# Moving the context maximum, its exponential and the scan of W to later places in each engine's slot

## The edit

On VectorE the maximum of the context rows is taken after the statistics of the routed layer's sum instead of ahead of the sum of the linear attention; the first two of the four statistics of the next tile's rows take a place ahead of that sum. On ScalarE the exponential of the context rows stands after the normalisation for the full attention, and the scan of W between the two halves of the normalisation for the routed layer; both stood near the slot's start. The split of the first context columns, which is done once, moves behind the maximum. The order of counts in `steps` follows.

```diff
@@ -314,7 +314,7 @@
     tbank = Banks(nc, ctx, "t", counted("t_filled", T_STAGES))
     wbank = Banks(nc, ctx, "w", counted("w_filled", W_STAGES))
 
-    steps = counted("steps", [("num", 6, 0), ("attn1", 4, 0), ("down", 5, -1), ("ln1a", 2, 1), ("scores", 1, -2),
+    steps = counted("steps", [("num", 6, 0), ("ln1a", 2, 1), ("attn1", 4, 0), ("down", 5, -1), ("scores", 1, -2),
                               ("ln1b", 2, 1), ("kvs", 2, 1), ("up", 4, -1), ("pv", 2, -2)])
     stats_ready = counted("stats_ready", [("attn1", 1, 0), ("ln1", 1, 1), ("up", 1, -1)])
     pool_steps = counted("pool_steps", [("attn1", 3, 0), ("ln1", 2, 1), ("up", 3, -1)])
@@ -624,17 +624,6 @@
                     split_rows(b - 1, 1 - p, range(N_EARLY))
                 if here(slot, 2) and j == 2 and slot.n > 0:
                     bound_cols(b, p, range(B_EARLY, DC))
-                if here(slot, 0):
-
-                    act.wait_ge(scan_loaded.sem, scan_loaded.after("scan", slot))
-                    nc.scalar.activation(work_b[:, 0:share], work_b[:, 0:share], ACT.Abs,
-                                         accum_out=wmax[:, slot.n:slot.n + 1]).then_inc(scanned.sem, 1)
-                if here(slot, 2):
-
-                    par = slot.n % 2
-                    act.wait_ge(cmax_ready.sem, cmax_ready.after("cexp", slot))
-                    nc.scalar.activation(crow[:], crow[:], ACT.Exp, bias=ncmax[:], accum_out=csum[:, par:par + 1]
-                                         ).then_inc(cexp_ready.sem, 1)
                 if slot.n == first:
                     bound_cols(0, 0, range(DC))
                 if here(slot, -1):
@@ -652,6 +641,11 @@
                     normalise(slot, "ln2", LN2, 0, ln2_half, ln2_loaded, 0)
                 if here(slot, -2):
                     high("probT", slot, probT, 1, scale=PS)
+                if here(slot, 0):
+
+                    act.wait_ge(scan_loaded.sem, scan_loaded.after("scan", slot))
+                    nc.scalar.activation(work_b[:, 0:share], work_b[:, 0:share], ACT.Abs,
+                                         accum_out=wmax[:, slot.n:slot.n + 1]).then_inc(scanned.sem, 1)
                 if here(slot, 0):
                     normalise(slot, "ln2", LN2, 0, ln2_half, ln2_loaded, 1)
                 if j == 2 and here(slot, -2):
@@ -676,6 +670,12 @@
                     act.wait_ge(rstd_ready.sem, rstd_ready.after("up", slot))
                     for g in range(2):
                         normalise(slot, "ln3", LN3, -1, ln3_half, ln3_loaded, g)
+                if here(slot, 2):
+
+                    par = slot.n % 2
+                    act.wait_ge(cmax_ready.sem, cmax_ready.after("cexp", slot))
+                    nc.scalar.activation(crow[:], crow[:], ACT.Exp, bias=ncmax[:], accum_out=csum[:, par:par + 1]
+                                         ).then_inc(cexp_ready.sem, 1)
                 if j == 2 and here(slot, 2):
                     split_cols(b, p, range(T_EARLY))
                 if slot.n == tiles:
@@ -877,9 +877,14 @@
                     split_cols(b, p, range(T_EARLY, DC))
                 if j == 2 and here(slot, -2):
                     split_rows(b - 1, 1 - p, range(N_EARLY))
-                if here(slot, 2):
-                    dve.wait_ge(c_loaded.sem, c_loaded.after("load", slot))
-                    nc.vector.tensor_reduce(ncmax[:], crow[:], AX_X, ALU.max, negate=True).then_inc(cmax_ready.sem, 1)
+                def ln1_stats(parts):
+                    if here(slot, 1):
+                        b1, j1 = batch(slot, 1)
+                        dve.wait_ge(x_loaded[j1], b1 * 16 + 16)
+                        for k in parts:
+                            nc.vector.bn_stats(st6[:, LN1, k, :], xt[:, j1, k * Q:(k + 1) * Q]).then_inc(steps.sem, 1)
+
+                ln1_stats((0, 1))
                 if here(slot, 0):
                     add(slot, "attn1", 0)
                     stats(slot, "attn1", 0, LN2)
@@ -906,14 +911,6 @@
                                             route[:, 3, :].unsqueeze(2).broadcast_to([P, E, R]), ALU.mult
                                             ).then_inc(wh_ready.sem, 1)
 
-                def ln1_stats(parts):
-                    if here(slot, 1):
-                        b1, j1 = batch(slot, 1)
-                        dve.wait_ge(x_loaded[j1], b1 * 16 + 16)
-                        for k in parts:
-                            nc.vector.bn_stats(st6[:, LN1, k, :], xt[:, j1, k * Q:(k + 1) * Q]).then_inc(steps.sem, 1)
-
-                ln1_stats((0, 1))
                 if here(slot, -2):
                     par = (slot.n - 2) // TPB % 2
                     tbank.wait_filled(dve, "scores", slot)
@@ -932,10 +929,6 @@
                     dve.wait_ge(steps.sem, steps.after("ln1b", slot))
                     nc.vector.memset(fence[:], 0.0)
                     nc.vector.bn_aggr(mv[:, LN1, :], st6[:, LN1, :, :]).then_inc(stats_ready.sem, 1)
-                if slot.n == first:
-                    bound(0)
-                    ctx_scale(0, 0)
-                    split_cols(0, 0, range(T_EARLY))
                 if here(slot, 1):
 
                     par = (slot.n + 1) % 2
@@ -958,6 +951,13 @@
                 if here(slot, -1):
                     add(slot, "up", -1, row_scale[:])
                     stats(slot, "up", -1, LN3)
+                if here(slot, 2):
+                    dve.wait_ge(c_loaded.sem, c_loaded.after("load", slot))
+                    nc.vector.tensor_reduce(ncmax[:], crow[:], AX_X, ALU.max, negate=True).then_inc(cmax_ready.sem, 1)
+                if slot.n == first:
+                    bound(0)
+                    ctx_scale(0, 0)
+                    split_cols(0, 0, range(T_EARLY))
                 if slot.n == -1:
                     dve.wait_ge(ra_loaded, 16)
                     nc.vector.tensor_reduce(rmax[:, 0:1], ra_raw, AX_X, ALU.max, apply_absolute_value=True
```

## The computation

```python
def layernorm(x): return (x - mean(x)) / sqrt(var(x) + 1e-5)

# linear attention: q = layernorm(x), k = v = ctx, a head is 64 rows (two heads in a tile of 128)
qh = softmax(heads(q), over the 64 rows of the head)
kh = softmax(heads(ctx), over the 2048 columns)   # its maximum and exponential are what moves
x = x + (heads(ctx) @ kh^T) @ qh
# routed low-rank layer
h = layernorm(x); top = argmax(h @ route_w.T)
x = x + (max(h @ route_w.T) * (h @ A[top].T)) @ Bw[top].T
# full attention against ctx
h = layernorm(x); x = x + softmax(h @ ctx.T) @ ctx
# dense layer: the largest entry of W, which the scan finds, sets the scale of its two fp16 halves
h = layernorm(x); x = x + h @ W.T + b + weight * (h @ A[:r].T) @ B[:, :r].T
```

## Where the time went without the edit

| | |
|---|---|
| time, median of 3 | 3289.01 us |
| the profiled execution's own time | 3295.02 us |
| its span | 3293.0 us |
| TensorE busy in the span | 2759.8 us (84%) |
| VectorE busy | 1650.8 us (50%) |
| ScalarE busy | 1060.8 us (32%) |
| GpSimd busy | 212.1 us (6%) |
| TensorE busy from 300 to 1700 us | 1058.15 of 1400 us, mean granted clock 0.88 |
| TensorE busy from 1900 to 3290 us | 1387.89 of 1390 us, granted clock 1.00 |

### One profiled run, no edit

One profiled execution on the slowest core, in us unless ns is written; L12 is line 12 of the kernel. 1 busy time (PEld: TensorE's weight loads), 2 busy tenths in 40 slices (PEclk: granted clock), 3 DMA queues, 4 the chain that ended last, 5 costly groups with the idle time before them and its releaser, 6 DMA issues. The chain is left out here.

```text
span 3293.0 us, 40743 instructions
## 1 busy us (share of the span) xinstructions
PE 2759.8 (84%) x16704; PEld 1556.8 (47%) x16704; DVE 1650.8 (50%) x3422; ACT 1060.8 (32%) x1511; POOL 212.1 (6%) x652
## 2 busy tenths in 40 slices
PE   2578678586786876877877599999999999999999
PEld 2445455454554544544553244444444444444444
DVE  6776677766766777667774632222222222222221
ACT  5553545535545454454442511101111101111100
POOL 0010001010010010110100000000000000000000
PEclk6788889798898898988899799999999999999999
DMA  5534646346455373554553622232222222222221
GB/s 215 150 89 147 168 121 193 120 116 198 109 156 148 115 210 101 141 176 127 149 141 106 204 77 77 64 77 56 73 77 77 68 74 62 67 77 77 71 58 39
DMA packets 462206, 376.62 MB, mean 114 GB/s; under 512 B 408067, under 2 KB 408067, under 8 KB 436995
## 3 DMA queue, kind: packets, MB, share of 16 engines
q1 hardware_dynamic: 462022, 374.03, 39.8%
HBM read 206.20 MB, written 67.11 MB: 83 GB/s over the span
## 5 line engine op out<-in xcount | busy, mean ns | idle before, releaser
L185 PE MATMUL bw_bank<-wt,lnT 128*128 128x512 f16 x4608 | 1012.9, 380 | 3.1 <-DVE wt L172 3.1
L185 PEld LDWEIGHTS bw_bank<-wt,lnT 128*128 128x128 f16 x4608 | 450.9, 98 | 545.4 <-DVE wt L172 5.0
L1381 DVE SCALAR_TENSOR_TENSOR xt<-bw_bank,unscale,xt 128x512 f32<-128x512 f32 x128 | 93.1, 748 | 790.9 <-PE bw_bank L1493 790.9
L185 PE MATMUL w_bank<-ra_sb,ln2T 128*128 128x136 f16 x1536 | 162.5, 300 | 249.9 <-DVE xt L704 244.6
L185 PE MATMUL w_bank<-ctxN,probT 128*128 128x512 f16 x1536 | 339.8, 380 | 26.2 <-DVE ctxN L172 13.7
L185 PE MATMUL bw_bank<-w,lnT 128*128 128x512 f16 x1536 | 337.4, 379 | 0.0
L1335 ACT ACTIVATE gate<-gate,small 128x4 f32<-128x4 f32 x32 | 9.5, 297 | 944.5 <-DVE small L1406 944.5
L1063 PE MATMUL w_bank<-kv,work_b 128*128 128x130 f32 x1024 | 160.2, 307 | 144.2 <-DVE xt L1001 115.8
L185 PEld LDWEIGHTS w_bank<-ra_sb,ln2T 128*128 128x128 f16 x1536 | 155.7, 139 | 257.4 <-DVE xt L704 251.4
L185 PEld LDWEIGHTS w_bank<-ctxN,probT 128*128 128x128 f16 x1536 | 147.9, 98 | 217.9 <-DVE probT L694 26.9
L185 PEld LDWEIGHTS bw_bank<-w,lnT 128*128 128x128 f16 x1536 | 148.2, 98 | 174.2 <-issue 0.8
(11 more groups left out here) (170 smaller groups left out, 3138.9 us busy)
## 6 DMA issues: line engine op xcount, KB each, us to landing
xt<-x SPq DMA_DIRECT2D x64, 1024.0 KB, 6.9
crow<-c_rows SPq DMA_DIRECT2D x32, 1024.0 KB, 7.0
ctxN<-c_rows SPq DMA_DIRECT2D x32, 1024.0 KB, 7.1
x<-xt SPq DMA_DIRECT2D x32, 1024.0 KB, 4.5
out<-xt SPq DMA_DIRECT2D x32, 1024.0 KB, 4.8
w<-c_cols SPq DMA_DIRECT2D x16, 1024.0 KB, 9.0
work_b<-w SPq DMA_DIRECT2D x32, 512.0 KB, 7.7
ctxT<-c_cols SPq DMA_DIRECT2D x16, 1024.0 KB, 9.0
```

Source lines behind the costliest of these rows:

```text
L185: last = nc.tensor.matmul(dst, left(hl, c), right(hr, c), start=(c == 0 and n == 0), stop=(stop and c == blocks - 1 and n == 2))
L1381: nc.vector.scalar_tensor_tensor(part, wbank.bank("main", slot, k)[:], unscale[:, 0:1], part, ALU.mult, ALU.add).then_inc(wbank.sem("main" ...
```

## Timing with the edit

The edit saved 1.2% of the run time.

The changed kernel took 3247.44 us (median of 4 executions, 3245.74 to 3249.22) against 3288.66 us in the same measurement for the kernel before: the ratio is 0.9876, with a 95% interval from 0.9859 to 0.9893. It is faster by 41 us, half of what was forecast, and lies 2 us above the range. Its profiled span is 3247.2 us.

What follows compares the result with a forecast made beforehand. The prediction took TensorE's wait for VectorE's sum, queued behind the maximum's wait for crow, as the bound. Some 3.3 us in 24 waiting slots and about 1 us in seven others made 86 us: 3203 us, range 3165 to 3245.

Steps and rivals of the forecast that it cites:

- the load of the x tile: First stage, ahead of the linear attention's sum: the two statistics need this load, landing about 1129.5 us; called the new bound.
- the net gain of a slot: First stage, per slot: some 3.3 us in 24 waiting slots and about 1 us in seven others, 86 us in all.
- about 1 us in seven others: First stage, seven slots besides the 24 waiting ones: a net gain of about 1 us each.
- The gross gain: Linear attention's sum in waiting slots: starts 4.5 us sooner, or 3.4 us with 4 MB of context in the queue.
- The price: 2.29 us maximum ahead of the routed layer's low halves: transposes, store and x load leave up to 1.4 us later.
- ScalarE's late scan and exponential: On ScalarE: the exponential and the scan, 2.2 and 1.2 us, fall into idle time.
- shorter gaps: TensorE's granted clock in the first stage, 0.88 against 1.00 later: may be restored a little; no time given.
- The way to a slower end: Maximum delays x load by 2.3 us, statistics wait as long as it did for crow: 3310 us; slower, chance 0.06.

## Afterwards

### Why the prediction was half right

The direction was forecast, and the time was not: 3203 us was predicted with a range from 3165 to 3245, and the kernel took 3247.44 us, a gain of 41 us instead of 86.

What bounds the kernel was read rightly. In the first stage, from 300 to 1700 us, TensorE stood 219.2 us in 26 slots (a slot is the stretch from one sum of the linear attention to the next) waiting for VectorE's sum before its next product, down, and the sum stood behind the maximum's wait for the context rows, 139.5 us in 19 slots. The change took that wait away. The prediction also named what would bound the sum next, the load of the x tile, which the two statistics now placed ahead of the sum need; they wait 126.8 us in 19 slots. This is the main cause of the small gain: the change swapped one DMA wait ahead of the sum for another. With the two statistics put back behind the routing steps and all else left as changed, the kernel took 3100.21 us, 147 us less than with the change as it stands.

The step that failed is the net gain of a slot, "net some 3.3 us in 24 waiting slots and about 1 us in seven others". In the slots that wait for a load it measured 2.5, 2.0 and 1.4 us, 2.0 on average, and in the others nothing; 24 times 1.3 us and seven times 1 us are an estimated 38 of the 45 us that are missing. It is made up of three terms.

- The gross gain, how much sooner the sum comes after the x load is issued, was put at 4.5 us, or 3.4 us in slots in which 4 MB of context stand in the DMA queue. It measured 3.9 and 3.7 us in the first kind and 3.7 us in the second. The 4.5 us were read from one slot in which the sum started 10.94 us after the x load was issued (1124.64 to 1135.58 us); the mean of the slots of its place in a batch is 9.94 us. Here only the size was off.
- The price was put at up to 1.4 us: the maximum of the context rows, moved ahead of the low halves for the routed layer, holds up their transposes in the one DMA queue, behind them those for the full attention, the store of x and the load of x. That mechanism is shown: the store came 1.4 to 1.6 us later in these slots, and in those with 4 MB of context the x load another 0.8 us, 2.2 us in all. With the maximum alone moved behind the low halves the kernel took 3191.02 us, 56 us less than with the change as it stands; part of these 56 us is TensorE's clock (down took 3.0 and 3.5 us instead of 4.9 us in two of four slots). The error was that the net gain hardly took this price off: 4.5 and 3.4 us less 1.4 us make 3.1 and 2.0 us, not 3.3.
- In the fourth slot of each batch VectorE splits context ahead of the sum and does not wait for a load. Exchanging a 2.29 us maximum for two statistics of 1.28 us was to give 1 us there, and did just ahead of the sum, which came 6.09 instead of 7.08 us after TensorE's transposes began. But from sum to sum it took 61.34 us, 61.32 before. The exchange takes no work out of that stretch: one maximum and the four statistics of the next tile's rows lie in it in both kernels, and VectorE is busy 52.2 us of it before and after; the store of x came 0.7 us later in it. That the maximum in its new place took the 1 us back is read from these rows, and no run shows it by itself.

The forecast that ScalarE's late scan and exponential fall into idle time fits the trace, in which no TensorE wait for them is listed; no kernel with these two alone was run. That shorter gaps would restore a little of TensorE's clock held only where the gap closes, as the last section shows; in the changed kernel TensorE's wait for the sum shrank from 8.4 to 7.6 us a slot, and the granted clock of the first stage rose from 0.88 to 0.89. The way to a slower end, the statistics waiting for x as long as the maximum did for the context rows, was right in kind and did not come so far: in the waiting slots the statistics start 4.8 us after the x load is issued, where the maximum had started 7.6 us after it, and they are 1.0 us shorter.

### What to carry to other kernels

Taking a wait away from ahead of a critical step gains only as far as the next thing that step then waits for: when another instruction is moved into the freed place, look up when its own input lands, here a load issued 0.4 us before the one whose wait was taken away. A step moved to "idle" time on one engine has a price wherever a queue behind it feeds the critical step, and that price is to be taken off in every slot before the terms are added: here 1.4 to 2.2 us a slot, of 3.7 to 3.9 us gained. Size a term by the mean of its slots, not by the one on the screen.

### What the runs showed of the hardware

Two short operations of GpSimd, on one number a row (L513 and L514), depend on what VectorE does beside them. In the kernel before, the low halves (L728, two inputs in SBUF, the on-chip memory) followed the statistics at once, and the two took 403 and 438 ns on average from 300 to 1600 us, 1.04 and 1.18 us beside L728:

```profile
L514 POOL TENSOR_TENSOR veps<-mv,consts 128x1 f32<-128x1 f32 x72 | 31.5, 438 | 0.0
L513 POOL TENSOR_TENSOR shift<-mv,consts 128x1 f32<-128x1 f32 x72 | 29.0, 403 | 1117.7 <-DVE mv L719 902.7 <-DVE mv L934 172.7 <-issue 42.3
```

With the maximum in that place (one input) they took 191 ns, here from the groups of GpSimd in the changed kernel (busy us, mean ns | idle before):

```profile
L513 POOL TENSOR_TENSOR shift<-mv,consts 128x1 f32<-128x1 f32 x75 | 14.3, 191 | 1160.1 <-DVE mv L719 944.7 <-DVE mv L931 172.2 <-issue 43.2
L514 POOL TENSOR_TENSOR veps<-mv,consts 128x1 f32<-128x1 f32 x75 | 14.3, 191 | 0.0
```

and with the maximum moved behind the low halves they were slow again, one ending with each of the two L728:

```profile
1040.70 2.29 DVE L728 TENSOR_TENSOR ln_half<-work_a,ln_half 128x1024 f16<-128x1024 f32 x2
1040.86 1.04 POOL L513 TENSOR_TENSOR shift<-mv,consts 128x1 f32<-128x1 f32 x1 [6.76 <-DVE mv L719]
1041.86 1.18 POOL L514 TENSOR_TENSOR veps<-mv,consts 128x1 f32<-128x1 f32 x1
```

So the change also made the scale for the full attention ready 1.8 us sooner after the statistics, a gain that the forecast did not hold; the transposes that use it stood in the DMA queue behind those of the late low halves, so it did not show in the time. The Trainium skill, page "SBUF — State Buffer", section "Who interferes with whom", says that a VectorE instruction with two inputs in SBUF contends with a GpSimd instruction that reads SBUF, and that `tensor_reduce`, which the maximum is, never does on trn2. The rows above agree, with 1.04 and 1.18 us beside the one and 0.19 us beside the other.

TensorE's clock showed what a wait costs beyond itself. In the changed kernel the down product of one slot, after 5.48 us of idle TensorE, ran at a granted clock of about 0.5, the 1.2 GHz level; with the statistics put back, without idle time before it, at 1.00, the 2.4 GHz level. Stretches of down, changed kernel first, then that experiment (us, busy times of PE, PEld, DVE, ACT and POOL with counts, granted clock, DMA share, GB/s):

```profile
1143.80:1149.20 5.40, 5.40 (x49) 5.40 (x50) 4.35 (x9) 0.00 (x0) 0.85 (x3) 0.52 0.21 85
```

```profile
1040.20:1043.20 3.00, 3.00 (x51) 2.88 (x49) 3.00 (x6) 0.00 (x0) 0.00 (x0) 1.00 0.86 360
```

The same 48 matmuls took 5.50 us in the one and 3.00 us in the other, so closing a gap of some 5 us gave up to 2.5 us more; on average over the stretches that end in the second and third slot of a batch it was 4.9 us in the changed kernel against 3.0 us, 1.9 us more.
